# Joining and routing in pieces, last chunk first, every chunk its own group

## The diff under test

Five things change. The three first loads of the attention's output, and the constants that the stage needs, are issued by the attention stage at its round 26 into buffers that outlive it. The chunks are taken from 7 down to 0, the order in which the attention finishes them. Every chunk is a routing group of its own. The routing of a chunk is cut into `scale_scores`, `choose`, `weigh` and `put`, which VectorE runs between the sums of the chunks one to three turns later; the two best are now found on the logits before the exponential, and the division by the softmax's sum is folded into the 1e-9 term. The gather of the rows of the first two expert slots moves from the start of `experts` to the end of `join_and_route`, after all scatters have landed. (Renamed indices and moved declarations are left out.)

```diff
+                if n == PREFETCHED_AT:
+                    for tile, name in ((keep.ident, "ident"), (keep.wr, "w_r"), (keep.wo, "w_o"), (keep.ln2, "ln2"), (keep.plan, "plan")):
+                        src = io[name].rearrange("(k p) o -> p k o", p=P) if name in ("w_r", "w_o") else io[name]
+                        sp.dma_start(tile[:], src).then_inc(keep.loaded, 16)
+                    for i in range(3):
+                        c = NC - 1 - i
+                        for b in range(2):
+                            sp.wait_ge(stored[b], 16 * (ROUNDS.index((1, c, b)) // 2 + 1))
+                        sp.dma_start(keep.ya[i][:], io["ya"][c * CH:(c + 1) * CH, :].rearrange("(t p) f -> p t f", p=P)).then_inc(keep.ya_in[i], 16)
...
-    GROUPS = ((0,), (1, 2), (3, 4, 5), (6, 7))
+    GROUPS = tuple((i,) for i in range(NC))
...
+            pool.wait_ge(rows_known, 1)
+            for s in range(2):
+                for t in range(TT):
+                    gather_rows(pool, io, keep, keep.rows[s], s, t).then_inc(keep.rows_in[s], 16)
...
             high_part(0)
             for c in range(NC + 1):
+                if c + 1 < NC:
+                    high_part(c + 1)
                 if c - 1 in closes:
                     roots(closes[c - 1])
-                if c + 1 < NC:
-                    high_part(c + 1)
+                if c - 2 in closes:
+                    rows(closes[c - 2])
                 if c >= 1:
                     keep_scores(c - 1)
                 if c < NC:
                     high_rows(c)
+                if c - 2 in closes:
+                    exps(closes[c - 2])
+                if c < NC:
                     squares(c)
-                if c - 1 in closes:
-                    exps(closes[c - 1])
-                    rows(closes[c - 1])
+            rows(G - 1)
+            exps(G - 1)
...
+            def best(g, weights, out):
+
+                n, rank = size(g), spread(plan[:, RANK], 1, size(g))
+                chain.step(dve.tensor_tensor(pick[:, 0:n], weights, spread(most[:, 0:n], 2, E), ALU.is_equal))
+                chain.step(dve.tensor_tensor(pick[:, 0:n], pick[:, 0:n], rank, ALU.mult))
+                chain.step(dve.tensor_reduce(one[:, 0:n], pick[:, 0:n], AX.X, ALU.max))
+                chain.step(dve.tensor_tensor(out, spread(one[:, 0:n], 2, E), rank, ALU.is_equal))
...
-            def route(g):
+            def scale_scores(g):
+
                 at, n = group_tiles(g), size(g)
-                logits, rank = lg[:, at, :], spread(plan[:, RANK], 1, n)
-                inverse_root(chain, var[:, at], root[:, at], r2[:, at], tmp[:, at], root_done, g + 1)
+                dve.wait_ge(root_done, g + 1)
+                chain.step(dve.reciprocal(r2[:, at], root[:, at]))
+                chain.step(dve.tensor_tensor(tmp[:, at], r2[:, at], r2[:, at], ALU.mult))
+                chain.step(dve.tensor_tensor(tmp[:, at], tmp[:, at], var[:, at], ALU.mult))
+                chain.step(dve.tensor_scalar(tmp[:, at], tmp[:, at], -0.5, 1.5, ALU.mult, ALU.add))
+                dve.tensor_tensor(r2[:, at], r2[:, at], tmp[:, at], ALU.mult).then_inc(r2_done, 1)
+                dve.wait_ge(r2_done, g + 1)
                 dve.wait_ge(lg_kept, GROUPS[g][-1] + 1)
-                dve.tensor_tensor(logits, logits, spread(r2[:, at], 2, E), ALU.mult).then_inc(r2_done, 1)
-                dve.wait_ge(r2_done, g + 1)
-                chain.step(dve.tensor_reduce(one[:, 0:n], logits, AX.X, ALU.max))
-                dve.tensor_tensor(logits, logits, spread(one[:, 0:n], 2, E), ALU.subtract).then_inc(shifted, 1)
-                dve.wait_ge(exps_done, g + 1)
-                chain.step(dve.tensor_reduce(one[:, 0:n], logits, AX.X, ALU.add))
-                chain.step(dve.reciprocal(one[:, 0:n], one[:, 0:n]))
-                chain.step(dve.tensor_tensor(logits, logits, spread(one[:, 0:n], 2, E), ALU.mult))
-
-                def choose(weights, out):
-                    chain.step(dve.tensor_reduce(top[:, 0:n], weights, AX.X, ALU.max))
-                    chain.step(dve.tensor_tensor(pick[:, 0:n], weights, spread(top[:, 0:n], 2, E), ALU.is_equal))
-                    chain.step(dve.tensor_tensor(pick[:, 0:n], pick[:, 0:n], rank, ALU.mult))
-                    chain.step(dve.tensor_reduce(one[:, 0:n], pick[:, 0:n], AX.X, ALU.max))
-                    chain.step(dve.tensor_tensor(out, spread(one[:, 0:n], 2, E), rank, ALU.is_equal))
-
-                choose(logits, picks[:, 0, 0:n])
-                chain.step(dve.scalar_tensor_tensor(w8[:, 0:n], picks[:, 0, 0:n], -2.0, logits, ALU.mult, ALU.add))
-                choose(w8[:, 0:n], picks[:, 1, 0:n])
+                chain.step(dve.tensor_tensor(lg[:, at, :], lg[:, at, :], spread(r2[:, at], 2, E), ALU.mult))
+                chain.step(dve.tensor_reduce(most[:, 0:n], lg[:, at, :], AX.X, ALU.max))
+
+            def choose(g):
+
+                at, n = group_tiles(g), size(g)
+                best(g, lg[:, at, :], picks[:, 0, 0:n])
+                chain.step(dve.scalar_tensor_tensor(w8[:, 0:n], picks[:, 0, 0:n], -3e38, lg[:, at, :], ALU.mult, ALU.add))
+                dve.tensor_tensor(lg[:, at, :], lg[:, at, :], spread(most[:, 0:n], 2, E), ALU.subtract).then_inc(shifted, 1)
+                dve.wait_ge(shifted, g + 1)
+                chain.step(dve.tensor_reduce(most[:, 0:n], w8[:, 0:n], AX.X, ALU.max))
+                best(g, w8[:, 0:n], picks[:, 1, 0:n])
                 chain.step(dve.tensor_tensor(pick[:, 0:n], picks[:, 0, 0:n], picks[:, 1, 0:n], ALU.add))
                 chain.step(dve.tensor_copy(chosen[:, at, :], pick[:, 0:n]))
                 chain.step(dve.tensor_reduce(added[:], pick[:, 0:n].rearrange("p t e -> p e t"), AX.X, ALU.add))
                 chain.step(dve.tensor_tensor(sofar[:], sofar[:], added[:], ALU.add))
                 dve.tensor_copy(sofar_b[g][:], sofar[:]).then_inc(chosen_done, 1)
-                chain.step(dve.tensor_tensor(w8[:, 0:n], logits, pick[:, 0:n], ALU.mult))
+
+            def weigh(g):
+
+                at, n = group_tiles(g), size(g)
+                dve.wait_ge(exps_done, g + 1)
+                chain.step(dve.tensor_reduce(total[:, 0:n], lg[:, at, :], AX.X, ALU.add))
+                chain.step(dve.tensor_tensor(w8[:, 0:n], lg[:, at, :], pick[:, 0:n], ALU.mult))
                 chain.step(dve.tensor_reduce(one[:, 0:n], w8[:, 0:n], AX.X, ALU.add))
-                chain.step(dve.tensor_scalar(one[:, 0:n], one[:, 0:n], 1e-9, None, ALU.add))
+                chain.step(dve.scalar_tensor_tensor(one[:, 0:n], total[:, 0:n], 1e-9, one[:, 0:n], ALU.mult, ALU.add))
                 chain.step(dve.reciprocal(one[:, 0:n], one[:, 0:n]))
                 dve.tensor_tensor(hn[:, at, C:C + E], w8[:, 0:n], spread(one[:, 0:n], 2, E), ALU.mult).then_inc(weights_done, 1)
...
             low_part(0)
             for c in range(NC + 1):
+                if c - 3 in closes:
+                    put(closes[c - 3])
+                if c + 1 < NC:
+                    low_part(c + 1)
                 if c - 1 in closes:
                     mean_squares(closes[c - 1])
-                if c + 1 < NC:
-                    low_part(c + 1)
+                if c - 2 in closes:
+                    scale_scores(closes[c - 2])
                 if c < NC:
                     add(c)
+                if c - 2 in closes:
+                    choose(closes[c - 2])
+                if c < NC:
                     low_rows(c)
+                if c - 2 in closes:
+                    weigh(closes[c - 2])
                 if c >= 1:
                     keep_scores(c - 1)
-                if c - 2 in closes:
-                    put(closes[c - 2])
-                if c - 1 in closes:
-                    route(closes[c - 1])
+            put(closes[NC - 2])
+            scale_scores(G - 1)
+            choose(G - 1)
+            weigh(G - 1)
             put(G - 1)
...
-            gather_rows(0)
-            gather_rows(1)
...
```

More of the change, by code:

```diff
@@ L912, in sequence_attention @@
     BLANKED_AT = range(8, 24)
+    PREFETCHED_AT = 26
     BLANK = E * N // len(BLANKED_AT)
@@ L1236, in size, with chunk_at @@
         return len(GROUPS[g]) * TPC
+    def chunk_at(i):
+        return NC - 1 - i
     MOST = max(size(g) for g in range(G))
@@ L1241, in join_and_route @@
         y = keep.y
-        ident = m.sb("jr_ident", [P, P])
-        wo = m.sb("jr_wo", [P, KC, C])
+        ident, wo, wr, ln2, plan, ya, ya_in, loaded = (keep.ident, keep.wo, keep.wr, keep.ln2, keep.plan, keep.ya, keep.ya_in,
+                                                       keep.loaded)
         woh = m.sb("jr_woh", [P, KC, C], F32R)
         wol = m.sb("jr_wol", [P, KC, C], F32R)
-        wr = m.sb("jr_wr", [P, KC, E])
         wrh = m.sb("jr_wrh", [P, KC, E], F32R)
         wrl = m.sb("jr_wrl", [P, KC, E], F32R)
-        ln2 = m.sb("jr_ln2", [P, KC])
-        plan = m.sb("jr_plan", [P, PLAN_COLS])
         before = m.sb("jr_before", [P, P], BF16)
@@ L1253, in join_and_route @@
```

(53 more changed lines are left out.)

## What the kernel has to compute

```python
y = jnp.einsum('bhts,bhsd->bhtd', att, v).transpose(0, 2, 1, 3).reshape(Bx, Tx, Cx)
x = x + y @ wo.T
flat = _rmsnorm(x, ln2_w).reshape(-1, Cx)
probs = jax.nn.softmax(flat @ router_w.T, axis=-1)
tp, ti = jax.lax.top_k(probs, TOPK)
tp = tp / (jnp.sum(tp, axis=-1, keepdims=True) + 1e-09)
weights = jnp.sum(tp[..., None] * jax.nn.one_hot(ti, NE, dtype=flat.dtype), axis=1)
for e in range(NE):
    hh = jax.nn.silu(flat @ w1[e].T) * (flat @ w3[e].T)
    out = out + weights[:, e:e + 1] * (hh @ w2[e].T)
return x + out.reshape(Bx, Tx, Cx)
```

## Baseline

| | us |
|---|---|
| median of 3 runs | 2606.47 |
| profiled execution, its own time | 2604.19 |
| its span | 2602.4 |
| PE busy | 2266.1 (87%) |
| DVE busy | 2099.1 (81%) |
| ACT busy | 1917.2 (74%) |
| POOL busy | 406.6 (16%) |

### Profiler output for the unedited kernel

The page is one execution under the profiler, slowest core; times in us unless marked ns, Lnnn a source line. Parts: engine busy times, 40 slices in busy tenths (PEclk is TensorE's granted clock), DMA queues, the critical chain, the costliest instruction groups (busy, mean ns, idle before and its releaser), DMA issues. The chain is left out here.

```text
span 2602.4 us, 46181 instructions
## 1 busy us (share of the span) xinstructions
PE 2266.1 (87%) x17563; PEld 1938.3 (74%) x17563; DVE 2099.1 (81%) x3509; ACT 1917.2 (74%) x3294; POOL 406.6 (16%) x446
## 2 busy tenths in 40 slices
PE   6379999999999768699999999999863399999997
PEld 5278998999999657466666666666552399999997
DVE  4889999999999877588999888888554277777775
ACT  2689999999999444577888888888653266666774
POOL 0000000000000000100000000000116645444453
PEclk8789999999999979799999999999976699999999
DMA  6023224314302157641211212131122766666663
GB/s 156 2 50 75 64 61 91 68 44 95 75 30 54 44 159 200 149 112 59 84 63 63 72 54 84 54 113 55 33 83 98 191 215 204 201 202 204 208 212 97
DMA packets 110019, 271.77 MB, mean 104 GB/s; under 512 B 27808, under 2 KB 72864, under 8 KB 98016
## 3 DMA queue, kind: packets, MB, share of 16 engines
q0 software_dynamic: 33072, 153.41, 21.7%
q1 hardware_dynamic: 76720, 115.27, 14.6%
HBM read 218.66 MB, written 83.67 MB: 116 GB/s over the span
## 5 line engine op out<-in xcount | busy, mean ns | idle before, releaser
L530 ACT ACTIVATE ga_above<-ga_s1b,s 128x512 bf16<-128x512 f32 x1024 | 635.8, 708 | 39.8 <-DVE ga_pos L601 32.9
L507 PE MATMUL ga_acc<-ge,ga_pos 128*128 128x195 bf16 x4096 | 392.9, 249 | 77.8 <-DVE ga_pos L601 73.5
L1193 DVE TENSOR_REDUCE sa_mx<-sa_ps_n 128x1 f32<-128x512 f32 (+2 forms) x576 | 368.9, 644 | 106.4 <-PE sa_ps_n L1076 59.8
L507 PEld LDWEIGHTS ga_acc<-ge,ga_pos 128*128 128x128 bf16 x4096 | 352.3, 98 | 81.0 <-DVE ga_pos L601 75.5
L507 PE MATMUL ga_acc<-gf,ga_neg 128*128 128x195 bf16 x4096 | 393.3, 249 | 13.9 <-DVE ga_neg L607 13.4
L1177 ACT ACTIVATE sa_ps_s<-sa_ps_s 128x512 f32<-128x512 f32 (+1 forms) x576 | 316.3, 549 | 117.7 <-PE sa_ps_s L1097 94.1
L1216 DVE TENSOR_TENSOR sa_pl<-sa_ps_s,sa_ph 128x512 fp32r<-128x512 f32 (+1 forms) x576 | 364.7, 636 | 10.5 <-ACT sa_ph L1185 9.7
L507 PEld LDWEIGHTS ga_acc<-gf,ga_neg 128*128 128x128 bf16 x4096 | 348.8, 98 | 26.8 <-DVE ga_neg L607 23.5
L1185 ACT ACTIVATE sa_ph<-sa_ps_s 128x512 fp32r<-128x512 f32 (+1 forms) x576 | 323.2, 561 | 16.9
L601 DVE TENSOR_TENSOR ga_pos<-ga_above,edge 128x2048 bf16<-128x2048 bf16 x216 | 262.2, 1214 | 8.1 <-ACT ga_above L530 7.4
L607 DVE TENSOR_TENSOR ga_neg<-ga_pos,edge 128x2048 bf16<-128x2048 bf16 x216 | 262.1, 1213 | 0.0
(11 more groups left out here) (309 smaller groups left out, 4785.3 us busy)
## 6 DMA issues: line engine op xcount, KB each, us to landing
sorted_rows<-sa_zeros SPq DMA_DIRECT2D x16, 2120.0 KB, 7.7
edge<-adj POOLq DMA_DIRECT2D x27, 1024.0 KB, 8.2
ga_s1b<-s_rows SPq DMA_DIRECT2D x32, 256.0 KB, 4.2
sa_qa<-q_high SPq DMA_DIRECT2D x64, 128.0 KB, 3.3
ga_edge<-adj POOLq DMA_DIRECT2D x5, 1024.0 KB, 9.5
va<-pq_va SPq DMA_DIRECT2D x16, 260.0 KB, 5.9
gp_space<-x SPq DMA_DIRECT2D x8, 512.0 KB, 4.7
ga_out<-x SPq DMA_DIRECT2D x8, 512.0 KB, 4.1
```

The costliest lines, as they stand in the source:

```text
L507: last = pe.matmul(acc[h % 2][:, it * 512 + r * GW:it * 512 + (r + 1) * GW], mask[:, n % MASKS, j, it * P:(it + 1) * P], g[:, jt * H + h, ...
L530: last = act.activation(above[quad % ABOVES][:, j, :], s1b[:, h, :], ACT.Relu, bias=keep.s[:, QUAD * n + j, 0, h:h + 1])
L1193: dve.tensor_reduce(mx[n % 2][:, it, kc:kc + 1], ps_n[f % 2][:, 0:cols], AX.X, ALU.max).then_inc(part_max[f % 2], 1)
```

## Forecast, written ahead of the run

GpSimd's scatter queue was taken to end the stage: places 1998, owners 2001, fetches 2005, scatters 2015, landed 2018, gathers 2023, barrier and constants 9 us, first expert work about 2032, 21 us less; predicted 2585 us, range 2574 to 2598.

## Timing with the edit

Change in run time: -1.2%.

| | before | after |
|---|---|---|
| median, us | 2607.26 (2605.55 to 2610.79, 4 runs) | 2574.49 (2573.92 to 2579.97, 4 runs) |
| ratio to before | 1 | 0.9877, 95% interval 0.986 to 0.9894 |
| span of the profiled execution, us | 2602.4 | 2572.5 |
| DVE busy, us | 2099.1 | 2117.1 |
| ACT busy, us | 1917.2 | 1928.3 |

The account below looks back on a forecast made before the run.

Parts of the forecast that it names:

- GpSimd's queue of scatters: Between attention and experts: GpSimd issues without a gap from 1981.40 to 2038.2 us, 1.28 us each, ending the stage.
- The loads issued ahead: At the stage's start: ScalarE starts near 1882 us instead of 1887.56, about 5 us earlier.
- A turn takes 12 to 13 us: VectorE's routing, from the third chunk on: eight routings take 59 us against some 32; half the extra fits into waits.
- the last places come at about 1998 us: End of VectorE's routing: last sum at about 1977 us, last places at 1998 us, 5 us later than before.
- GpSimd no longer falls behind: GpSimd's scatters: one-chunk groups need 8 scatters, 10.2 us, less than VectorE's chunk; last group and two fetches remain.
- Landed 3 us after the last issue: After GpSimd's last scatter: scatters issued to 2015 us have landed at 2018 us.
- gathers, barrier and first constants another 14 us: From landing to first expert work: four gathers, 5 us, issued by 2023 us, then barrier and first constants 9 us.
- The sum: Start of the experts: first expert work at about 2032 us against 2052.92, 21 us less; the experts shift as a whole.
- The danger named, turns of 16 us: Finer routing chains VectorE, ScalarE and TensorE into 16 us turns; places after 2020 us, time about 2612 us; slower 0.04.

## Review

### Why the prediction was right, and where its sizes were off

The main cause, first. Both kernels end the stage with a run of indirect DMAs that GpSimd issues without a gap, one each 1.27 us, and the experts begin only when it is through. Before, the run has 42 DMAs and starts at 1981.40 us, when VectorE delivers the places of chunks 3 to 5 together. After, it has 34 and starts at 1959.90 us, with the places of the fifth chunk taken. So the last scatter is issued 35.2 us earlier (2001.99 instead of 2037.21): 21.5 us from the earlier start, of which 2.2 lie ahead of the stage, 10.2 us from eight issues fewer, and 3.5 us because one slow issue is gone. 7.0 us are lost again between the last scatter and the first expert work (22.7 instead of 15.7 us). That this run ended the stage before the change was shown by ten extra fills of GpSimd in it: they took 10.05 us and made the whole kernel 10.1 us slower.

Two parts of the change carry the gain, and each was taken out, the second together with ScalarE's new order. With the four groups of before and all else as changed, the kernel took 2585.95 us: the smaller groups are worth 11.5 of the 32.8 us. There the run still has 42 DMAs but starts at 1964.21 us, so 21 us of the gain (13.9 of the stage's 26.0 in the profiled executions) come without small groups, mainly from shorter turns and an earlier first turn. With the small groups and the routing in one piece, in ScalarE's old order, turns took 15.1 us instead of 10.9 and the kernel 2598.18 us: cutting the routing into pieces that VectorE runs in its waits is worth 23.7 us. Small groups put into the old kernel alone made it slower, 2610.52 us. Loading the first chunks and the constants during the attention gives 8.0 us of the medians, 5.2 of them in the stage; moving the row gather gives nothing that can be measured.

The forecast's mechanism is there, but its sizes were off in opposite directions and partly cancelled: the last places came 14 us earlier than forecast, and the way from them to the experts was 6.7 us longer. The measured 2574.49 us lies only 0.5 us inside the range given, 2574 to 2598.

Point by point:

- *GpSimd's queue of scatters, 42 issues at 1.28 us each, ends the stage before the change.* Right, and shown by the extra fills. The pace was read too evenly: 42 such issues are 53.8 us, and the stretch from 1981.40 to 2038.2 us has 56.8. The rest is one issue of 4.43 us.
- *The loads issued ahead start the stage about 5 us earlier.* Right in the stage: counted from its start, ScalarE's first work came 5.6 us sooner. With the loads put back at the stage's start the stage was 5.2 us longer and the kernel took 2582.5 us, 8.0 us more; the difference between the two figures is not explained.
- *A turn takes 12 to 13 us; the last places come at about 1998 us, 5 us later than before.* This is the term that was mis-sized most. The prediction added the 7.4 us of a chunk's routing to a turn and let half of it fit into VectorE's waits. Routed in one piece in the kernel before, none of it fitted: turns took 16.2 us against 8.9 without routing. In the changed kernel a turn took 10.9 us. 4.2 of these 5.3 us came with the pieces (and ScalarE's order), which fill waits of 4.0 us a turn; the other 1.1 us came with the new formulas, the order of chunks, the loads ahead or the moved gather, and were not separated. The last places came at 1983.96 us, 9 us earlier than before (2.2 of them from the stage's earlier start) instead of 5 later.
- *GpSimd no longer falls behind.* Only nearly. It still waits for places, 1.0 to 2.0 us a chunk, up to 1959.90 us. After the last sum, places come 7 to 8 us apart and a group's 8 issues need 10.2 us, so it issues without a gap from there to the last scatter and fetches the expert weights 3 us after their rows were known (1987.35 and 1990.45 us).
- *Landed 3 us after the last issue; gathers, barrier and first constants another 14 us.* It was 6.67 us of waiting and 15.1 us. The landing is the term that was missed: the last 8 scatters are behind the two weight fetches, 2.2 MB each, of which the second took 13.9 us to land, and the DMA engines were busy all the time from 1995 to 2005 us (mean share 1.00 and 0.97). In the kernel before, scatters ahead of the fetches landed after 2.4 to 3.6 us, the first one behind them after 12.2 us, and the last, issued 24 us after the second fetch, after 2.5 us. In the changed kernel the last scatter starts only 10.2 us after that fetch and has landed 7.6 us later. The Trainium skill, Perfetto Trace Analysis, section DMA Instruction — SWDGE (GPSIMD), says that the end of such an instruction in the profile is when the last descriptor has been written, not when the data have moved. This trace agrees: the instructions take 0.97 us, the landings the 2.4 to 12.2 us just given.
- *The sum.* Predicted first expert work at 2032 us, measured 2024.69; predicted 21 us less for the kernel, measured 32.8. Of the 11.8 us between the two, 7.3 lie here: places 14 us earlier than forecast (2.2 of them from the stage's earlier start), less 6.7 us: 2.0 for the queue that was still full, 3.7 for the longer landing, 1.1 for gathers, barrier and constants together. The experts took 1.7 us less, and the medians lie 2.9 us further apart than the two profiled executions (32.8 against 29.9); no experiment here tied these to the change, so their adding to the gain is luck.
- *The danger named, turns of 16 us.* It was real: put into the old kernel, the small groups gave turns of 16.2 us, last places at 2023 us and 2610.5 us in all, where the danger was put at 2020 and 2612. Of ScalarE's table loads, named there as a part of it, the stage has 14 after and 8 before, 1.28 us each. The Trainium skill, ScalarE: Activation LUTs, section What ACT_TABLE_LOAD costs, puts a switch at about 2.66 us with a drain. Here the load at 1943.26 us is followed by the exponential at 1944.55, 1.29 us later, and no drain is to be seen; the trace decides, so a turn pays 2.6 us for its two loads, on an engine that was busy 9.2 of 11 us.

How far the parts add up: from the kernel before, small groups alone cost 3 us or so; the loads ahead, the order of chunks, the new formulas and the moved gather together took that to 2598.2 us; cutting the routing into pieces gave 23.7 us more. The 11.5 us of the small groups and the 23.7 us of the pieces are each measured with the other in place, so they are not to be added. What the new formulas, the order of chunks and ScalarE's order do by themselves was not separated. Up to 4.4 of the 11.5 us are one slow issue, of which below.

### What to carry to other kernels

When one engine ends a stage by working off a queue, look for the last moment at which that queue was empty and count what is left in it from there. A faster producer gains what it brings that moment forward (17 us here, even with the large lots); what it saves on later lots gains nothing. Smaller lots cost the producer more instructions, so they pay only together with an order that puts those instructions into waits it already has: list its waits in one turn, and cut the work into pieces of their length. Measure such a pair together, since each half alone can look useless or harmful.

### What the runs showed of the hardware that was not expected

One scatter issue on GpSimd took far longer than the others: 4.43 us before the change, 5.40 us in the changed kernel with the four groups of before, 5.43 us with the extra fills, against 0.97 us for the rest. The kernel before, VectorE and GpSimd:

```profile
2025.05 4.64 DVE L1659 TENSOR_TENSOR expert_low<-expert_raw,expert_high 128x4308 fp32r<-128x4308 f32 x1 [24.38 <-ACT expert_high L1535]
2026.10 4.43 POOL L1373 DMA_INDIRECT sorted_rows<-jr_hn,jr_place_at  x1 [0.30 <-issue]
```

In all three the slow issue begins while VectorE takes the low part of the first expert's weights, one instruction of 4.64 us, and ends 0.84 us after that instruction: at 2030.53 us against 2029.69 here, at 2013.19 against 2012.35 with the four groups of before, at 2040.77 against 2039.93 with the fills. An issue that had begun before it (2024.83 us) took its usual 0.97 us. In the other five kernels GpSimd is through with its scatters before that instruction starts, and no issue of the stage is slow; in the changed kernel by 0.23 us (2002.96 against 2003.19), and that is luck. So the traces put the slow issue down to that VectorE instruction; no run moved it away to prove it. The queue otherwise kept a pace of 1.27 us an indirect DMA, whatever the DMA engines had to do.
